# Cross attention: POOL widens the next batch's mask in front of the split of a later context

## What was changed

GpSimd's work of a batch was: widen this batch's mask, bias this batch's x, split the context of the batch three later. Now it is: bias this batch's x, widen the mask of the next batch, split the context of the batch three later. The mask of batch 0 is widened ahead of the loop, before the first split, and the wait for `s_tg` (the bias of x) stands behind both. Loads, buffers and the other engines are as they were.

```diff
                 pool.sem_inc(s_cl, 2)
-                pool.wait_ge(s_tg, 1)
-
-                def body(b):
+
+                def widen_mask(b):
                     pool.wait_ge(s_mask[b.par], 16 * (b.half + 1))
                     at_least(pool, s_sm, XH * (b.n - 1))
                     pass_wait(pool, s_pass_pool)
                     pool.tensor_scalar(mbias[:, b.par, :], mraw[:, b.par, :], BIG, -BIG,
                                        ALU.mult, ALU.add).then_inc(s_mb, 1)
+
+                def bias_x(b):
                     pool.wait_ge(s_x[b.par], 16 * (b.half + 1))
                     at_least(pool, s_x1, b.n - 1)
                     pool.tensor_tensor(xbias[:, b.par, :], xb[:, b.par, :], tgbo[0:SQ, :],
                                        ALU.add).then_inc(s_xb, 1)
+
+                def body(b):
+                    bias_x(b)
+                    if later(b, 1):
+                        widen_mask(later(b, 1))
                     if later(b, 3):
                         split(later(b, 3))
 
+                widen_mask(fixed(0))
                 split(fixed(2))
+                pool.wait_ge(s_tg, 1)
                 batches(pool, body)
```

## What the kernel has to compute

```python
def xattn(q, k, v, attn_mask, Wq, bq, Wk, bk, Wv, bv, Wo, bo):   # 16 heads of 16
    Q, K, V = q @ Wq.T + bq, k @ Wk.T + bk, v @ Wv.T + bv
    scores = einsum('bhqd,bhkd->bhqk', Q, K) / sqrt(16)
    scores = where(attn_mask, scores, finfo.min)
    A = einsum('bhqk,bhkd->bhqd', softmax(scores), V)
    return A @ Wo.T + bo

# x: 32 x 100 x 256, ctx: 32 x 361 x 256, mask: 32 x 100 x 361
x = x + tanh(g_xattn) * xattn(layernorm(x), ctx, ctx, mask, ...)
x = x + tanh(g_ffn) * switch_head_attention(layernorm(x), ...)   # 8 heads, 8 experts
```

## Baseline

| what | value |
|---|---|
| time, median of 3 runs (lowest, highest) | 2058.17 us (2057.41, 2060.99) |
| profiled execution: its own time, its span | 2054.61 us, 2053.0 us |
| TensorE matmul busy over the span | 1911.7 us, 93% |
| VectorE busy | 1497.5 us, 73% |
| ScalarE busy | 1141.0 us, 56% |
| GpSimd busy | 930.7 us, 45% |
| load of a context, issue to landing, median | 3.4 us |
| the cross attention stage in the trace, about | 112 to 652 us |

### Profiler output for the unedited kernel

One profiled execution on the slowest core, in us unless ns is written; L12 is line 12 of the kernel. 1 busy time (PEld: TensorE's weight loads), 2 busy tenths in 40 slices (PEclk: granted clock), 3 DMA queues, 4 the chain that ended last, 5 costly groups with the idle time before them and its releaser, 6 DMA issues. The chain is left out here.

```text
span 2053.0 us, 59140 instructions
## 1 busy us (share of the span) xinstructions
PE 1911.7 (93%) x13454; PEld 1177.6 (57%) x13454; DVE 1497.5 (73%) x4285; ACT 1141.0 (56%) x3588; POOL 930.7 (45%) x1361
## 2 busy tenths in 40 slices
PE   5788899899889799999999999968999999999998
PEld 2577777777777555444444444436555555555553
DVE  6477777778778795255555555556999999999989
ACT  3477777777778644444444444434555555555543
POOL 3112112211221200266666666653766666767767
PEclk9899999999999899999999999987999999999999
DMA  3676776677666248200000000034222222222201
GB/s 115 120 102 99 103 104 101 104 100 110 100 105 88 82 199 318 124 26 26 26 26 26 26 26 26 26 107 149 83 71 75 76 73 75 71 75 70 84 14 64
DMA packets 192135, 174.07 MB, mean 85 GB/s; under 512 B 51921, under 2 KB 183378, under 8 KB 190034
## 3 DMA queue, kind: packets, MB, share of 16 engines
q1 hardware_dynamic: 189906, 165.06, 35.6%
q0 software_dynamic: 2176, 8.39, 1.2%
HBM read 112.41 MB, written 60.98 MB: 84 GB/s over the span
## 5 line engine op out<-in xcount | busy, mean ns | idle before, releaser
L1343 POOL TENSOR_TENSOR o_side<-o_side,o_tmp 128x256 f32 (+1 forms) x528 | 397.5, 753 | 193.3 <-POOL o_side L1343 73.5
L1069 ACT ACTIVATE big<-e_pv,gates 128x128 f32<-128x128 f32 x800 | 228.0, 368 | 292.1 <-PE e_pv L1131 290.6
L609 ACT ACTIVATE c_ex<-c_sm,c_nmax 100x361 f32<-100x361 f32 x512 | 302.6, 593 | 122.5 <-DVE c_nmax L499 109.6
L499 DVE CUSTOM_DVE_ANT_0 c_sm<-c_ps,c_mbias 100x361 f32<-100x361 f32 x512 | 269.3, 527 | 118.4 <-PE c_ps L687 59.4
L1464 ACT ACTIVATE o_tmp<-o_py,gates 128x256 f32<-128x256 f32 x528 | 221.9, 474 | 192.0 <-PE o_py L1537 141.8
L1131 PE MATMUL e_pv<-e_vhi,e_xhi 128*128 x800 | 303.2, 379 | 1.2 <-ACT e_out L1059 1.2
L1537 PE MATMUL o_py<-o_whi,a_chi 128*128 128x512 f16 x800 | 303.7, 380 | 0.6 <-DVE o_side L1397 0.3
L1131 PE MATMUL e_pv<-e_vlo,e_xhi 128*128 x800 | 303.2, 379 | 0.0
L1131 PE MATMUL e_pv<-e_vhi,e_xlo 128*128 x800 | 303.2, 379 | 0.0
L1537 PE MATMUL o_py<-o_whi,a_clo 128*128 128x512 f16 x800 | 303.1, 379 | 0.0
L1537 PE MATMUL o_py<-o_wlo,a_chi 128*128 128x512 f16 x800 | 303.0, 379 | 0.0
(11 more groups left out here) (166 smaller groups left out, 3401.3 us busy)
## 6 DMA issues: line engine op xcount, KB each, us to landing
qk<-e_out SPq DMA_DIRECT2D x16, 1600.0 KB, 5.2
c_kst<-k_parts SPq DMA_DIRECT2D x256, 90.2 KB, 4.9
v<-e_out SPq DMA_DIRECT2D x20, 640.0 KB, 3.3
a_q<-qk SPq DMA_DIRECT2D x64, 200.0 KB, 2.5
a_k<-qk SPq DMA_DIRECT2D x64, 200.0 KB, 2.4
a_v<-v SPq DMA_DIRECT2D x64, 200.0 KB
c_ctx<-in_ctx_t SPq DMA_DIRECT2D x32, 361.0 KB, 3.4
e_wst<-in_v_w POOLq DMA_DIRECT2D x8, 1024.0 KB, 8.1
```

Of the source, the lines that this page charges most:

```text
L499: dve.tensor_tensor_reduce(out=sm[:, h % 4, :], in0=p_s[0:SQ, h % 2, 0:SK], in1=mbias[:, b.par, :], scale=-0.25 / WS, scalar=BIG, op0=ALU. ...
L609: act.activation(ex[:, h % 4, 0:SK], sm[:, h % 4, :], ACT.Exp, scale=-1.0, bias=nmax[:, h % 4:h % 4 + 1], accum_out=den[:, b.par, HEAD[h]: ...
L1069: act.activation(tmp[:, hh, e, :], p_v[:, hh, 1, e * PD:(e + 1) * PD], ACT.Copy, scale=gate).then_inc(s_av, 1)
L1343: pool.tensor_tensor(side[:, x.t, :], side[:, x.t, :], tmp[:, slot(x, r), j, :], ALU.add).then_inc(s_pool, 1)
```

## Expected

The prediction took GpSimd's work order, which delays VectorE's first masking in cross attention, as the bound: 2058.2 - 56.9 (mask wait) - 6 (clock) + 3 (knock-on waits) = about 1998 us, range 1982 to 2016.

## On the chip

Run time went down by 3.6%.

| | before | after |
|---|---|---|
| time, median | 2059.11 us (2057.41 to 2060.99) | 1983.14 us (1982.29 to 1987.06) |
| ratio of after to before, 95% interval | | 0.9635 (0.9618 to 0.9651) |
| span of the profiled execution | 2053.0 us | 1981.9 us |
| cross attention, first to last masking | 588.6 us | 517.6 us |
| everything behind it | 1377.4 us | 1377.0 us |

The kernel is 76 us faster; before is here the median of four runs, three of which stood in the table ahead. In the two traces 71.1 us of the gain are seen, as the profiled execution of before (2054.61 us) was 4.5 us under its median; 71.0 of them lie in cross attention. The lines of the file move by eight behind the change, so L499 of before is L507 of after.

The account below looks back on a forecast made before the run.

Parts of the forecast that it names:

- The wait for the mask is not hidden: Cross attention, batch starts: VectorE's wait for the widened mask, 56.9 us over 28 batches, was exposed; nearly all would be saved.
- The mask lands in time: Cross attention: mask load, issued one microsecond before the context's, would be ready near 402.1; VectorE could have started at 403.5.
- Nothing takes the stall's place: Cross attention: key loads, triggered right after the first masking, would move forward with the batch; no new stall replaces the old.
- A third of the clock's loss: TensorE in cross attention: of 21.6 us granted clock lost, about a third follows from the stalls; 6 us more come back.
- knock-on waits: Cross attention: waits such as VectorE's for scores would give some of the saving back; 3 us taken off.

## Review

### Why the kernel became faster, and where the forecast was right

The main cause of the gain is one wait. GpSimd works in program order and sat in front of a later context that had not landed, while the next batch's mask lay ready behind it; VectorE waited for that mask at the start of 29 batches, 57.5 us in all, and 2.1 us are left. With only the split put back in front of the mask the kernel took 2056.87 us, the time of before.

The forecast said, point by point:

- **The wait for the mask is not hidden, and nearly all of 56.9 us comes back.** Right: 55.4 us of it went. In one batch's start in the trace after, the widening of 0.5 us begins 1.9 us ahead of the first masking.
- **The mask lands in time although its load is issued only a microsecond ahead of the context's.** Right: 2.5 us from issue to widening.
- **Nothing takes the stall's place, as the key loads move forward with the batch.** Right. SyncE's waits for the low half of the keys fell from 67.7 to 9.6 us, and TensorE waited for queries four times, 3.4 us in all. The margin is not large: with the context's load issued ahead of the queries' and GpSimd left as it was, 21.5 us of such waits appeared and the kernel took 2007.79 us.
- **A third of the clock's loss, 6 us, comes back, and knock-on waits, such as VectorE's for scores, take 3 us.** This is the step that failed, in size and for the second part in sign. VectorE's wait for scores did not grow, it fell by 16.6 us, from 59.4 to 42.8. The forecast gave 3 us for clock and knock-on together, 13 to 14 us too little. The wait for the mask gave 1.5 us less than forecast, so the traces account for some 11 of the 15 us by which 1998 missed 1983.14 us. The rest is no step of the mechanism: the profiled execution of before was 4.5 us faster than the median of before. The measured time lies only 1.1 us inside the range of 1982 to 2016, so that the range held owes something to luck.

Why the clock gave more: in the trace before, TensorE was granted 0.50 in 14 stretches of about 3.4 us, each at the end of or right behind a wait for the mask of 1.98 to 3.72 us, and at that clock scores came later than VectorE could take them. One of them, VectorE in the trace before: the batch started at 406.14 us after 2.64 us of waiting, TensorE's clock was 0.50 from 407.9 to 411.2, and the next masking came 1.47 us late:

```profile
410.30 0.08 DVE L499 DVE_READ_ACCUMULATOR2_ANT c_nmax<- 100x1 f32 x1
411.85 0.53 DVE L499 CUSTOM_DVE_ANT_0 c_sm<-c_ps,c_mbias 100x361 f32<-100x361 f32 x1 [1.47 <-PE c_ps L687]
```

That is the level of 1.2 GHz instead of 2.4. No such stretch is left in the stage after, so all of this loss followed from the stalls and not a third. What it was worth in time shows batch by batch, the first two left out. In the trace before, VectorE waited for scores 2.10 us on average in the 14 batches with a stretch at 0.50 and 1.16 us in the 16 without, so a stretch cost 0.94 us and all of them 13 us. In the trace after it is 1.03 us in every batch on average; the 3 to 4 us that this adds to the fall are small waits with no slow clock beside them, and why they went was not tried.

The runs tie the clock to the length of the stall and not to the change's order. With stalls of 1.1 us put into every batch of the new kernel by two memsets, the clock stayed at 1.00 and the time rose by 36 us, the length of the stalls. With two multiplications in their place the clock was 0.95 again: TensorE waited 2.34 to 2.90 us in 14 batches, with a stretch at 0.50 at each, and 1.67 us or less in the other 18, with none. VectorE's wait for scores, counted with the 8.4 us at the very start, was 60.0 us there, as before the change. With the mask widened between the halves of the split, 27 mostly short waits of 29.4 us in all cost about their own length (2009.20 us). The trace of before could have told this: every 0.50 stretch of the stage but the one at the start stood at or behind a long stall. The forecast took a third where it would have borne out the whole.

A stall of about 2 us is not a sure sign, though: two waits of before, of 2.05 and 2.25 us, had no slow stretch behind them, one of 1.98 us had, and what decides between these was not tried. Nor must it be VectorE that TensorE waits for: with the context's load issued first, the one slow stretch followed a wait of 2.11 us for queries.

The Trainium skill, page "TensorE: Matmul & The Clock Gate", section "What's actually happening", says that TensorE's clock has two levels, half and full, and that it falls when the engine has been idle and comes back after sustained work. By that rule the traces agree: 0.50 behind the long stalls, 1.00 where the stalls are short or gone.

### What to carry to other kernels

An engine that takes its work in program order should not have, in front of what the next step waits for, something whose load may still be under way and which nobody needs for a while: order its work by when each input lands and when each result is needed. Look at what such an engine was idle for just before the late item; here GpSimd was busy for 103.6 of the 588.6 us of the stage and still held it up. When a removed stall leaves a nearly full TensorE, count the half-speed stretches behind that stall as well: here the 14 of them were worth 13 us beside the 55.4 us of the wait itself.

### What the runs showed of the hardware

VectorE and GpSimd slow each other where both take operands from on-chip memory. The filler multiplication of 128 x 480 took 0.64 us where it was shortest and up to 2.0 us beside GpSimd. VectorE and then GpSimd in the run with two multiplications, one batch's start:

```profile
294.88 1.89 DVE L512 TENSOR_TENSOR c_fill<-c_fill 128x480 f32<-128x480 f32 x1
```

```profile
294.42 1.84 POOL L457 TENSOR_TENSOR c_ctxlo<-c_ctx,c_ctxhi 128x722 f16<-128x722 f32 x1
296.22 1.13 POOL L473 TENSOR_TENSOR c_xbias<-c_xb,c_tgbo 100x256 f32<-100x256 f32 x1
```

GpSimd's subtraction takes 1.56 us and its bias of x 0.73 us elsewhere. The memset, 0.46 us in all 64 executions, was never stretched, nor were the maskings (at most 0.54 us), one of whose two inputs comes from TensorE's accumulators. The Trainium skill, page "SBUF — State Buffer", section "SBUF: two separate sides", says that VectorE with two inputs from this memory and a GpSimd instruction that reads it take turns at one pair of ports, each for a whole instruction. By that rule the trace agrees in who is slowed and who is not. The records overlap, as each operation above began before the other ended, but their lengths fit such turns if a record takes in the time spent waiting for the port: begun when the subtraction ended at 296.26, a multiplication of 0.64 us would end at 296.90 (the record ends at 296.77), and a bias of 0.73 us begun at 296.77 would end at 297.50 (297.35). That is an estimate for this one place, from the times above; no run here tests it.
